# Output projection in three half-precision products of high and low parts

**Trace summary.** One profiled execution on the slowest core, in us unless ns is written; L12 is line 12 of the kernel. 1 busy time (PEld: TensorE's weight loads), 2 busy tenths in 40 slices (PEclk: granted clock), 3 DMA queues, 4 the chain that ended last, 5 costly groups with the idle time before them and its releaser, 6 DMA issues. The chain is left out here.

```text
span 3909.4 us, 83803 instructions
## 1 busy us (share of the span) xinstructions
PE 3529.1 (90%) x28672; PEld 2260.5 (58%) x28672; DVE 2686.7 (69%) x5563; ACT 2122.6 (54%) x3488; POOL 1726.4 (44%) x1395
## 2 busy tenths in 40 slices
PE   2799999999999999999999983299999999999997
PEld 1466766667666666666666762155555555555554
DVE  3787877878778777787777866865555555655654
ACT  1555555555555555555555552266656666665664
POOL 1234233343333433324333220156666766666666
PEclk9799999999999999999999986599999999999999
DMA  7422323223232232332322205323333332323233
GB/s 131 62 42 46 54 50 52 42 46 54 47 51 46 46 54 44 51 49 46 54 43 49 39 17 141 121 38 68 50 64 49 69 69 46 67 47 66 47 49 45
DMA packets 297487, 219.80 MB, mean 56 GB/s; under 512 B 107846, under 2 KB 284680, under 8 KB 297208
## 3 DMA queue, kind: packets, MB, share of 16 engines
q1 hardware_dynamic: 188562, 155.40, 20.9%
q0 software_dynamic: 107264, 62.29, 10.1%
q10 hardware_dynamic: 1496, 0.01, 0.0%
HBM read 115.76 MB, written 62.74 MB: 46 GB/s over the span
## 5 line engine op out<-in xcount | busy, mean ns | idle before, releaser
L1937 POOL DMA_INDIRECT out_dram<-contrib,idx_cur x256 | 600.0, 2344 | 341.4 <-DVE contrib L1789 230.1
L1760 DVE SCALAR_TENSOR_TENSOR hTs<-hTe,scales,hTs 128x456 f16<-128x456 f32 x514 | 322.5, 686 | 462.8 <-ACT hTs L1235 462.8
L1540 DVE TENSOR_TENSOR pr<-pr,bias_t 114x684 f32<-114x684 f32 x512 | 481.5, 965 | 85.0 <-ACT pr L1094 85.0
L962 PE MATMUL SC<-xgT,ws 128*128 128x456 f16 x2316 | 469.2, 357 | 0.4 <-issue 0.4
L1094 ACT ACTIVATE pr<-SC 114x684 f32<-114x684 f32 x512 | 374.6, 747 | 145.1 <-PE SC L484 145.1
L403 PE MATMUL G<-img,w1t 128*128 128x392 f32 x768 | 344.2, 539 | 73.5 <-DMA img<-turned 56.9
L1881 POOL CAST qkp<-qkraw 114x256 f16<-114x256 f32 x128 | 90.4, 730 | 721.9 <-DVE qkraw L1471 721.9
L1930 POOL DMA_INDIRECT xg<-xn_rows,idx_cur x264 | 306.9, 1163 | 116.7 <-issue 60.3
L962 PEld LDWEIGHTS SC<-xgT,ws 128*128 128x128 f16 x2316 | 227.2, 98 | 221.5 <-issue 3.8
L545 PE MATMUL SC<-yT,w1m 128*128 128x456 f16 x1536 | 321.8, 356 | 18.0 <-DVE yT L1441 17.4
L1235 ACT ACTIVATE hTs<-hTe,scales 128x456 f16<-128x456 f32 x514 | 330.9, 670 | 0.0
(11 more groups left out here) (280 smaller groups left out, 7088.7 us busy)
## 6 DMA issues: line engine op xcount, KB each, us to landing
raw<-in_x_dram SPq DMA_DIRECT2D x192, 196.0 KB, 6.3
img<-turned SPq DMA_DIRECT2D x384, 98.0 KB, 2.8
we<-in_L_ffn_W_dram SPq DMA_DIRECT2D x34, 1024.0 KB, 7.7
out_dram<-stage SPq DMA_DIRECT2D x32, 456.0 KB
xn_rows<-stage SPq DMA_DIRECT2D x32, 456.0 KB
xg<-xn_rows,idx_cur POOLq DMA_INDIRECT x264, 3.6
out_dram<-contrib,idx_cur POOLq DMA_INDIRECT x256, 5.5
bias_by_distance<-pr SPq DMA_DIRECT2D x1, 2429.6 KB, 29.5
```

The source lines that it names most:

```text
L962: last = pe.matmul(RING[bank2(key)][:, 0:W], ws1[eb][:, wp, c, m * 128:(m + 1) * 128], xgT[:, xp, c, :], start=c == 0 and i == 0, stop=c = ...
L1540: dve.tensor_tensor(pr[g % 4][:, :, :], pr[g % 4][:, :, :], bias_t[:, 2 * pair:2 * pair + 2, :], ALU.mult).then_inc(probs_done, 1)
L1760: dve.scalar_tensor_tensor(hTs[:, 1, m, :], hTe[:, m, :], scale_at(scales, 2, e), hTs[:, 0, m, :], ALU.mult, ALU.subtract).then_inc(h_spli ...
L1937: pool.indirect_dma_start(out=out_rows, out_offset=bass.IndirectOffsetOnAxis(ap=idx_cur[k4][:, t:t + 1], axis=0), in_=contrib[k][:, t, :], ...
```

**Starting point.**

| what | value |
|---|---|
| median of 3 runs | 3908.82 us (3907.87 to 3909.85) |
| profiled execution | 3911.18 us, span 3909.4 us |
| granted TensorE clock, mean | 0.965 of full speed |
| TensorE busy (matmuls) | 3529.1 us, 90% |
| VectorE busy | 2686.7 us, 69% |
| ScalarE busy | 2122.6 us, 54% |
| GpSimd busy | 1726.4 us, 44% |
| output projection's matmuls, f32, median of one | 379 ns, 512 of them |

**Task.**

```python
def attn(x, ln1_w, Wq, Wk, Wv, rel_bias, scale, Wo, ln2_w, W1, W2):   # x: 64 x 228 x 256, normalised h
    ...                                                             # 16 heads, softmax, causal, bias
    y = jnp.einsum('bhqk,bkhd->bqhd', attn, v).reshape(B, S, E)
    y = y @ Wo + x                                                  # the output projection
    z = _rms_norm(y, ln2_w)
    z = jax.nn.relu(z @ W1) @ W2
    return z + y

h = tok(x, ...)                                  # patches of 64 images, two dense layers
h = jnp.concatenate([h, txt], axis=1)
h = h + attn(_layernorm(h), ...)
h = h + ffn(_layernorm(h), ...)                  # 8 experts, each takes its top 3648 tokens
```

**Patch.** Wo is loaded into the room of yT, squared and summed for a norm, scaled by a power of two and split into a high and a low half-precision part in front of the loop. In the loop ScalarE makes the scaled high part of the transposed attention output in place of a plain copy, VectorE makes its low part in a new step between the two halves of the first norm's statistics, TensorE makes 24 half-precision products in place of 16 full-precision ones, and VectorE takes the scale out in the addition that it already had. The diff, cut to its core:

```diff
...
@@ -137,7 +137,7 @@
         b1t = s1("b1t", [128, KC])
         b2t = s1("b2t", [T, D])
         wqkv = s1("wqkv", [128, 2, KC, 3 * D], F16)
-        wo = s1("wo", [128, KC, D])
+        wo = s1("wo", [128, 2, KC, D], F16)
         w1m = s1("w1m", [128, 2, KC, HID], F16)
         w2m = s1("w2m", [128, 2, MC, D], F16)
         wr = s1("wr", [128, KC, NE])
...
@@ -623,16 +626,27 @@
                 pe_transposes(part, ("yT", c), lambda t: yn[:, t, c * 128:(c + 1) * 128])
 
         def pe_wo(part, j):
-            for c in range(KC):
-                part.wait_evacuated(pe, "yT", c)
+            pe.wait_ge(mlp_split, 1)
+
+            def products(t, orders, first, last):
+                for n, (c, wp, yp) in enumerate(orders):
+                    if t == 0 and yp == 0 and wp == 0:
+                        pe.wait_ge(y_high, KC * j + (c + 1))
+                    if t == 0 and yp == 1:
+                        part.wait_evacuated(pe, "yT", c)
+                    done = pe.matmul(part.g("wo", t // 2)[0:T, t % 2 * D:(t % 2 + 1) * D], yh[:, yp, c, t * T:(t + 1) * T],
+                                     wo[:, wp, c, :], start=first and n == 0, stop=last and n == len(orders) - 1)
+                return done
+
+            highs = [(c, wp, yp) for c in range(KC) for wp, yp in PARTS if yp == 0]
+            lows = [(c, wp, yp) for c in range(KC) for wp, yp in PARTS if yp == 1]
             for b in range(2):
                 part.wait_free(pe, "wo", b)
-                for half in range(2):
-                    t = 2 * b + half
-                    for c in range(KC):
-                        last = pe.matmul(part.g("wo", b)[0:T, half * D:(half + 1) * D], yT[:, c, t * T:(t + 1) * T],
-                                         wo[:, c, :], start=c == 0, stop=c == KC - 1)
-                pe_block(part, ("wo", b), last)
+                products(2 * b, highs, True, False)
+            for b in range(2):
+                products(2 * b, lows, False, True)
+                done = products(2 * b + 1, highs + lows, True, True)
+                pe_block(part, ("wo", b), done)
 
         def pe_y2T(part, j):
             for b in range(2):
...
@@ -1135,9 +1149,11 @@
                     wait_standing(act, hid_made, MC * j + (m + 1))
                     act.activation(hT[:, 0, m, :], hid_bank(m), ACT.Relu).then_inc(hid_high, 1)
 
-            def yT_evacuate(part):
+            def y_transposed(part):
                 for c in range(KC):
-                    act_evacuate(part, ("yT", c), yT[:, c, :])
+                    part.wait_filled(act, "yT", c)
+                    act.activation(yh[:, 0, c, :], part.g("yT", c)[:, 0:W], ACT.Identity,
+                                   scale=word(w_scale, Y_K)).then_inc(y_high, 1)
 
             def x2_transposed(j):
                 for c in range(KC):
...
@@ -1169,15 +1185,17 @@
             exps(part, 0)
             act.wait_ge(mlp_folded, 1)
             flat = lambda t: t.rearrange("p c n -> p (c n)")
-            squares_of(wo[:, :, :], yT[:, :, 0:D], WO_SUM, mlp_squares)
+            squares_of(wo_raw, words(w2m)[:, 0:KC * D].rearrange("p (c n) -> p c n", c=KC), WO_SUM, mlp_squares)
             squares_of(flat(w1m_raw), words(w1m), W1_SUM, mlp_squares)
+            act.wait_ge(mlp_squares, 1)
             squares_of(flat(w2m_raw), words(w2m), W2_SUM, mlp_squares)
             act.wait_ge(mlp_scale, 1)
+            high_weights(wo[:, 0, :, :], wo_raw, WO_K, mlp_high)
             high_weights(w1m[:, 0, :, :], w1m_raw, W1_K, mlp_high)
             high_weights(w2m[:, 0, :, :], w2m_raw, W2_K, mlp_high)
 
             def iteration(part, i):
-                yT_evacuate(part)
+                y_transposed(part)
                 x2_transposed(i - 2)
                 y2_transposed(part)
                 squares(part)
...
@@ -1354,7 +1372,11 @@
 
             def mlp_split_weights():
                 dve.wait_ge(mlp_norms, 1)
+                dve.tensor_copy(w_norms[:, WO_K:WO_K + 1], SC[1][:, 1, 484:485])
+                dve.tensor_scalar(w_norms[:, Y_K:Y_K + 1], w_norms[:, 5:6], 512.0, None, ALU.mult)
                 step(dve.tensor_copy(w_norms[:, 1:4], SC[1][:, 1, 484:487]))
+                step(exponents(Y_K, WO_K + 1, 8))
+                step(dve.tensor_tensor(wo_unscale[:, :], word(w_unscale, Y_K), word(w_unscale, WO_K), ALU.mult))
                 step(dve.tensor_tensor(w_norms[:, Y2_K:Y2_K + 1], w_norms[:, Y2_K:Y2_K + 1], w_norms[:, 5:6], ALU.mult))
                 step(dve.tensor_scalar(w_norms[:, Y2_K:Y2_K + 1], w_norms[:, Y2_K:Y2_K + 1], 1.0, 512.0, ALU.add, ALU.mult))
                 step(exponents(Y2_K, Y2_K + 1, 6))
...
@@ -1388,13 +1412,19 @@
                 part.wait_filled(dve, *key)
                 dve.tensor_copy(dst, part.g(*key)[0:dst.shape[0], 0:cols]).then_inc(evacuated[part.bank(*key)], 1)
 
-            def stats(src, mv, done):
+            def sums_of(src):
                 for t in range(NT):
                     last = dve.bn_stats(st[:, t, :], src[:, t, :])
                 step(last, apart=True)
+
+            def stats_of(mv, done):
                 for t in range(NT):
                     last = dve.bn_aggr(mv[:, t, :], st[:, t, :])
                 last.then_inc(done, 1)
+
+            def stats(src, mv, done):
+                sums_of(src)
+                stats_of(mv, done)
 
             def front_a(part, j, first):
 
...
@@ -1411,7 +1441,10 @@
                 for b in range(2):
                     part.wait_evacuated(dve, "tok2", b)
                 dve.wait_ge(text_in, 16 * (j + 1))
-                stats(h0, mv1, ln1_stats)
+                sums_of(h0)
+                if not first:
+                    y_low(part, j - 1)
+                stats_of(mv1, ln1_stats)
 
             def front_xs(j, tiles):
                 dve.wait_ge(ln1_scales, j + 1)
...
@@ -1522,12 +1555,18 @@
                 dst = logits_all[:, at:at + NT, :] if isinstance(j, int) else logits_all[:, bass.ds(at, NT), :]
                 dve.tensor_copy(dst, SC[1][0:T, 0, 0:NT * NE].rearrange("p (t e) -> p t e", e=NE)).then_inc(router_copied, 1)
 
+            def y_low(part, j):
+                for c in range(KC):
+                    dve.wait_ge(y_high, KC * j + (c + 1))
+                    dve.scalar_tensor_tensor(yh[:, 1, c, :], part.g("yT", c)[:, 0:W], word(w_scale, Y_K), yh[:, 0, c, :],
+                                             ALU.mult, ALU.subtract).then_inc(evacuated[part.bank("yT", c)], 1)
+
             def tail(part, j):
 
                 for b in range(2):
                     part.wait_filled(dve, "wo", b)
-                    dve.tensor_tensor(y2[:, 2 * b:2 * b + 2, :], part.g("wo", b)[0:T, :].rearrange("p (t d) -> p t d", d=D),
-                                      xa[:, 2 * b:2 * b + 2, :], ALU.add).then_inc(evacuated[part.bank("wo", b)], 1)
+                    dve.scalar_tensor_tensor(y2[:, 2 * b:2 * b + 2, :], part.g("wo", b)[0:T, :].rearrange("p (t d) -> p t d", d=D),
+                                             wo_unscale[0:T, :], xa[:, 2 * b:2 * b + 2, :], ALU.mult, ALU.add).then_inc(evacuated[part.bank("wo", b)], 1)
 
             def masked_probs(part, j):
 
...
@@ -1604,6 +1643,7 @@
             part = Part("last", PAIRS)
             for half in range(2):
                 normalise_turned(j, half)
+            y_low(part, j)
             tail(part, j)
             router_out(j - 1)
             y2_low(part, j)
```

More of the change, by code:

```diff
@@ L194, in early_fusion_kernel @@
         assert MC == 2 * NT
+        wo_raw = yT[:, :, 0:D]
         words = lambda t: t[:, :, :, :].rearrange("p a c n -> p (a c n)").bitcast(F32)
@@ L199, in early_fusion_kernel @@
         warm = s1("warm", [1, 2])
[L200 to L203, removed]
+        w_norms = s1("w_norms", [128, 8])
+        w_exp = s1("w_exp", [128, 8], I32)
+        w_scale = s1("w_scale", [128, 8], I32)
+        w_unscale = s1("w_unscale", [128, 8], I32)
         r2_unscale = s1("r2_unscale", [128, 2])
+        wo_unscale = s1("wo_unscale", [128, 1])
         sum_ones = s1("sum_ones", [128, 128])
@@ L290, in early_fusion_kernel @@
             sem("mlp_folded"), sem("mlp_squares"), sem("mlp_norms"), sem("mlp_scale"), sem("mlp_high"), sem("mlp_split"))
-        ones_ready, xs_high, y2_high = sem("ones_ready"), sem("xs_high"), sem("y2_high")
+        ones_ready, xs_high, y_high, y2_high = sem("ones_ready"), sem("xs_high"), sem("y_high"), sem("y2_high")
         first_half_made, first_half_taken, exp_loaded = sem("first_half_made"), sem("first_half_taken"), sem("exp_loaded")
@@ L379, in early_fusion_kernel @@
         QKV_K, Y2_K, W1_K, W2_K = range(4)
+        Y_K, WO_K = 6, 7
         word = lambda tensor, k, rows=128: tensor[0:rows, k:k + 1].bitcast(F32)
@@ L531, in pe_w1 @@
             if m == 0:
-                pe.wait_ge(mlp_split, 2)
+                pe.wait_ge(mlp_split, 3)
             if m == 2:
@@ L786, in _ @@
```

(8 more changed lines are left out.)

**Predicted.** TensorE, busy 66.90 of 70.20 us per pass, bounds the stage except where it waits for an operand. Plus 0.25 us over 31 passes gives 8 us, preparation and last pass 3 more: likeliest 3920 us, range 3887 to 3947.

**After the run.** Change in run time: +1.2%.

The changed kernel takes 3953.88 us (median of 4 runs, 3950.8 to 3957.23) against 3908.35 us before: ratio 1.0117, 95% interval 1.0104 to 1.013. It is 45.5 us slower. In the profiled executions the span went from 3909.4 to 3953.1 us, and the first phase holds all of it: the first product behind that phase starts at 2386.3 us before and at 2431.3 us after.

A forecast was written before the change was run, and what follows sets the result against it.

The forecast's parts named there:

- slower, through GpSimd's chain: First norm: y's low part delays statistics about 1.28 us, GpSimd's chain ends near 1014.95, xs starts about 0.85 later; slower 0.42.
- the middle of 0.25 us per pass: Loop passes: the middle taken for xs beside GpSimd's additions, plus 0.25 us in each of 31 passes, giving 8 us.
- plus 1.27 us if GpSimd gets its additions in first: xs beside GpSimd's residual additions: each pass grows by 1.27 us if GpSimd gets its additions in first.
- 0 to 0.4 if the two engines take turns: xs beside GpSimd's residual additions: each pass grows by about 0 to 0.4 us if VectorE and GpSimd take turns.
- the 3 us set down for preparation: Ahead of the loop: extra weight preparation (eight small VectorE steps, two passes over the weight) and the last pass, estimated 3 us.
- the stated range: Whole kernel: a time from 3887 to 3947 us, likeliest 3920.
- y2 0.65 us earlier: Output projection: with products at 2.78 us for 3.68, the second sum y2 should be done about 0.65 us earlier.
- The other side: VectorE finishes both xs steps before GpSimd's additions, y2's low part 0.65 us earlier: 3892 us; chance of faster 0.36.

**Why the prediction was wrong in size, and what set the time.**

**The main cause.** The change slows the kernel by 45.5 us because VectorE's two new operations for the low part of y (1.29 us) stand ahead of the second half of the first norm's statistics. GpSimd's chain of seven small steps starts from these. Its end releases xs (the input scaled by the first norm, made by VectorE) and at once GpSimd's own residual additions. Run side by side, xs ends 0.15 us after the additions; behind xs in VectorE's queue stands the low part of y2, for which TensorE stops in each pass. The additions end 1.21 us later, so the low part of y2 starts 1.21 us later, and the usual pass goes from 70.11 to 71.32 us. With the statistics put first and all else as changed, the kernel took 3919.1 us (12.5 us over the kernel before, where the change cost 45.5); with a mere 1.18 us of VectorE work that nothing uses put at that place in the kernel before, it took 3947.9 us (41.3 us over).

**The account.** From the profiled executions. From the first statistics of the loop to the last, 30 passes, the changed kernel takes 43.7 us more: 27 usual passes at 1.21 us are 32.7; five passes that were 1.65 us longer than the usual one, with TensorE at a lower clock, are 8.3; the 30th pass was such a long one too and took 2.9 us more than its like before; the first two passes together added nothing. The loop starts 2.0 us later (the first pass's h is added at 163.99 us, where it was at 161.99). That is 45.9 against 45.5 measured (43.7 between the two profiled spans). The 2.0 are put down to the preparation of the weights, which is argued and not shown: the loop's first statistics start at 164.1 to 164.8 us in the three kernels without that preparation and at 165.0 to 166.8 in the four with it.

**Right: slower, through GpSimd's chain.** The prediction said that the low part delays the statistics by about 1.28 us, that the chain was only 0.5 us ahead of its use, and that xs and the low part of y2 would therefore come later although TensorE had less to do. The traces show that: the chain ends 1.21 us late, xs starts 0.76 us late and its two steps take 2.79 us in place of 2.34.

**Wrong: how much.** The step that failed is the middle of 0.25 us per pass. The prediction priced a pass at plus 1.27 us if GpSimd gets its additions in first, at 0 to 0.4 if the two engines take turns, and took 0.25 for all 31 passes. Both prices were good and the choice between them was not: GpSimd got in first in all usual passes, which cost 1.21 us each, and in a single one, the second of the loop, VectorE's first xs step got through, and that pass was 70.23 us long, 0.12 more than the usual one before. In the usual pass xs began 0.09 us ahead (1032.26 against 1032.35) and still took 1.51 and 1.36 us for its two steps, while an undisturbed one takes 0.41; GpSimd's first addition took its usual 1.28. At full price, 31 times 1.27 plus the 3 us set down for preparation is 42 us, 3951; the stated range ended at 3947, below this worst case of the prediction's own. What it left out altogether is the lower clock in the long passes, some 10 us in six passes.

**Wrong: y2 0.65 us earlier.** The prediction charged nothing for the wait ahead of the projection. Its 0.65 us hold where TensorE can start the high products as soon as ScalarE's high part is there: with the low part of y left out, y2 was done 0.62 us earlier than before. But the first block goes into the PSUM bank that held the transposed y, and now VectorE's low part, not ScalarE's copy, is the last to read it. TensorE waits 1.28 us more at that point (37.3 us in the loop), and y2 is 0.5 us later, not 0.65 earlier. With the statistics put first this was the binding path, as GpSimd's additions waited for the late y2, and it cost 0.43 us per pass; in the changed kernel it is hidden behind the later chain.

**The other side, named as faster by 0.65 us a pass.** It needed VectorE to finish xs ahead of GpSimd's additions, and no pass did that; the one in which the first xs step got through gave back 1.10 us of the 1.21. With the additions held back until xs was made, xs took 0.74 us for the two and TensorE stopped waiting for the low part of y2; the changed kernel then took 3926.9 us. That the two running side by side costs time is shown. That it could be had for nothing is not: that kernel held the additions back until all four xs steps were made, TensorE had new waits elsewhere, and it was still 20 us slower than the kernel before. Holding them back for the first two steps alone was not tried.

**Where the saving of the cheaper products went.** With the low part of y left out and 24 half-precision products kept, TensorE did 0.86 us less per pass and the usual pass was 70.12 us, against 70.11 before. The saving turned into a longer pause in front of the hidden layer's products, 0.99 us in place of 0.37, because GpSimd's additions ended when they did before and the low part of y2 with them.

**The skill and the trace.** The Trainium skill, SBUF — State Buffer, "Who interferes with whom", says that VectorE and GpSimd share a port pair which one instruction holds whole, and that a VectorE instruction with two SBUF inputs contends with a GpSimd instruction that reads SBUF. The trace agrees on both: xs stretched from 0.74 to 2.79 us for two beside GpSimd's additions, and GpSimd's step of 0.20 us became 0.49 beside a VectorE operation with two SBUF inputs.

**What to carry to other kernels.**

When an engine gets new work, ask first what stands behind it in its own queue and which other engine starts from that; a place that looks like a gap can be the head of a chain that goes round three engines back to the bottleneck. Follow also who is now the last reader of each PSUM bank, since the next block in that bank starts only then. A saving on the busiest engine is worth nothing where it ends in a wait for that chain: here six kernels had a pass of 61.9 us plus the start of the low part of y2, with cheap or dear products. And where two engines that disturb each other are released by the same event, price the worse outcome in full unless a trace shows the other.

**What the runs showed of the hardware.**

A pause of TensorE can cost more than itself. In the changed kernel some passes have the low products at half clock just behind the pause. Busy time by engine in stretches of 2 us of such a pass (us, busy and instructions, granted clock, DMA):

```profile
603.00:605.00 2.00, 0.72 (x3) 0.10 (x1) 2.00 (x5) 1.26 (x7) 1.20 (x3) 1.00 0.00 0
605.00:607.00 2.00, 1.97 (x6) 0.85 (x7) 1.35 (x4) 0.55 (x1) 1.92 (x4) 0.55 0.00 0
607.00:609.00 2.00, 2.00 (x7) 0.78 (x6) 0.58 (x1) 0.55 (x1) 2.00 (x2) 0.60 0.00 0
609.00:611.00 2.00, 2.00 (x17) 1.43 (x15) 0.98 (x3) 1.44 (x3) 0.81 (x1) 1.00 0.00 0
```

and TensorE's timeline there:

```profile
604.43 0.37 PE L548 MATMUL SC<-yT,w1m 128*128 128x456 f16 x1 [1.07 <-DVE yT L1474]
605.03 4.36 PE L548 MATMUL SC<-yT,w1m 128*128 128x456 f16 x13 [0.23 <-DVE yT L1474]
```

Thirteen products take 4.36 us in place of 2.68: the clock stands at 1.2 GHz, half of 2.4, for most of it. In the two kernels whose usual pauses for the low part of y2 were 0.37 and 0.23 us, and in the one that had none, no pass between 200 and 2300 us did this; with pauses of 0.92 to 1.46 us, 5 to 9 of 28 or 29 passes did. The pass goes on without making it up. The length of one pause does not decide it alone: with the statistics put first TensorE stops for 1.56 us ahead of the projection in each pass, and the clock stayed up. The Trainium skill, TensorE: Matmul & The Clock Gate, "HAM oscillation — how this bites in real kernels", tells of the clock falling back in waits between groups of products. The trace agrees on that, but the waits there are of about 3 to 5 us and these are shorter. Why the same pause brings the clock down in one pass and not in the next was not tried; with the delay ahead of the statistics it was every third pass from the fifth on.

Also unexpected: who wins when VectorE's first xs step and GpSimd's first addition start within 0.1 us of each other. Recorded 0.09 us ahead, VectorE's step was the one stretched each time, to 1.51 us, and the addition kept its 1.27. Recorded 0.10 us ahead, it took 0.41 or 0.42 us in one pass each of three kernels, where the addition took 1.44, and was stretched in one pass of a fourth. And whoever started when, once the addition had the upper hand the two xs steps ended 0.15 us after the two additions did, with xs started from 0.7 us behind them to 0.09 us ahead.
